# A fused feed-forward and Mamba layer on one core: the convolution is issued behind the y sum of the last chunk, and silu(gate) times up is formed tile by tile from PSUM for groups of four tiles

## The chip, the cores and the metric

The kernel runs on one core of a Trainium2 chip. The metric is the device time of one execution in microseconds (us), from the first instruction to the last. Three executions of the kernel before took 792.63, 794.52 and 795.45 us; the median is 794.52 us.

## The reference

Three layers follow each other on an input of 16 sequences of 256 tokens with 128 features. The first and the third are the same feed-forward layer, whose linear maps quantize both operands to FP4 in blocks of 16; the second is a Mamba layer.

```python
def ffn(x):                                   # fp4(): blockwise max/6 as scale, round to the FP4 grid
    gate = fp4(x) @ fp4(w_gate).T             # 352 columns
    y = fp4(x) @ fp4(w_up).T
    h = silu(gate) * y
    return fp4(h) @ fp4(w_down).T

def mamba(x):
    xi, z = split(x @ in_proj_w.T)            # 256 + 256
    xc = silu(causal_conv(xi, conv_w, 4 taps) + conv_b)
    dt, B, C = projections of xc              # softplus for dt
    h_t = exp(dt * A) * h_{t-1} + (dt * xc) * B ;  y_t = sum_n h_t * C      # 16 states
    return ((y + xc * D) * silu(z)) @ out_proj_w.T

x = x + 0.5 * ffn(layernorm(x))
x = x + mamba(layernorm(x))
x = x + 0.5 * ffn(layernorm(x))
```

## The kernel before, in words

All engines run the same software pipeline, written out by hand: a loop over iterations i from -5 to 19, in which each engine has its own fixed order of work and waits on semaphores. In iteration i the Mamba scan works on sequence i. Its 16 states are 8 chunks c of 2 states j; a scan of state (c, j) is one VectorE (DVE) instruction over 128 x 512 (`scan_state`, L727). Ahead of it ScalarE (ACT) forms the factor dA (L464), either in PSUM (`dA_ps`) or, for the five states (1,1), (2,0), (2,1), (3,0) and (4,0), in SBUF (`dA_sb`); DVE forms dBx once for each chunk (L707) from BC in SBUF and dtx in PSUM. Behind it GpSimd (POOL) multiplies with C (`hC_chunk`, L369: both sources in SBUF), and TensorE (PE) adds the transposed products into y_ps (`sum_states`, L877). Since hC of a chunk comes one chunk later, hC of chunk 7 of sequence i-1 and its y sum (`sum_states(k, -1)`) stand in iteration i.

In the same iteration PE prepares sequence i+1: the z projection (L913) into f_ps, then the four-tap convolution as 8 matmuls into a_ps (L919, semaphore conv_ps). ACT takes both through Silu: zs (L518), then xc (L522), which waits for conv_ps. From xc come B and C (`bc_ps`, L944) and dt (`dt_ps`, L965).

Feed-forward tiles go through four steps in four iterations: start, head, body and end. A body has two tiles of 128 tokens at the beginning and the end of the run, and four in the iterations 3 to 12, where the first layer of one sequence and the third of another go together. In the body PE computes gate and up of each tile into two bank pairs in turn, g_ps/u_ps and f_ps/a_ps (L891, L892; the first tile at the end of the iteration ahead, the others behind `sum_states(k, -1)`, when zs and xc have been taken out of f_ps and a_ps). ACT, behind zs and xc, applies Silu to the gate (L491) and copies up to SBUF (L492). A third tile on PE waits until both have left the banks of the first. DVE, behind scan (4,1), then multiplies `sg` and `up` of the whole group (L774, semaphore h_ready) and takes the maximum of each block of 16 (`block_max`, L693). The quantization of h follows over DVE, POOL (`by_block`, L361) and ACT.

The order of DVE in the stretch that the change touches is this (before):

```python
scan_state(k, 1, 1)
scan_state(k, 2, 0)
dBx_chunk(k, 3)
if k.tail: ...                    # y3 = y_ps * silu(z), L760
scan_state(k, 2, 1)
scan_state(k, 3, 0)
dBx_chunk(k, 4)
```

POOL has in the same stretch, in this order: hC of chunk 7 of the sequence before, h_xn of the group in its last step (L361), hC of chunk 0, x_xn (L361, waits for x_inv, which DVE makes just ahead of scan (1,1)), hC of chunk 1, hC of chunk 2 and so on; each hC waits for both scans of its chunk.

## Time and profile before

| | |
|---|---|
| median of 3 executions | 794.52 us |
| lowest, highest | 792.63, 795.45 us |
| the profiled execution | 794.5 us, its span 792.7 us |
| mean granted TensorE clock of it | 0.879 |
| busy: PE, DVE, ACT, POOL | 585.5, 702.0, 540.2, 564.1 us |

The span is the time from the first to the last instruction of the profiled execution; 1.8 us of its own time lie around it. Busy time is the time in which an engine runs at least one instruction. The granted clock is a share of full speed; 1.0 is 2.4 GHz and 0.5 is 1.2 GHz. A row of the timeline gives start, duration, engine, line, operation, result and sources, the number of instructions that it merges, and in brackets the idle time ahead with what ended it.

### The profile page before, as it was taken

To read this page: it belongs to the slowest core of one execution; us is meant where nothing else is said; L and a number is where in the kernel's file an instruction comes from. 1 tells how busy PE (TensorE), PEld (TensorE's weight loads), DVE (VectorE), ACT (ScalarE), POOL (GpSimd) and SP (SyncE) were. 2 spreads that over 40 slices of the span, in tenths; PEclk is the share of its full clock that TensorE was granted. 3 is DMA by queue.
4 is the path that set the end of the run, shared out by engine and by line. 5 is a ranking of instruction groups with operands and counts; after the bars stand their busy time and mean duration, and the time that the engine had idled before them with its cause. 6 is when DMAs were issued, how large, how long until landed. Compare 5 with 4: busy or idle time off the path is not lost. (4 is left out here: it accounts for less than half of the span.)

```text
span 792.7 us, 9694 instructions
## 1 busy us (share of the span) xinstructions
PE 585.5 (74%) x3095; PEld 459.7 (58%) x3095; DVE 702.0 (89%) x984; ACT 540.2 (68%) x1207; POOL 564.1 (71%) x382
## 2 busy tenths in 40 slices
PE   2667778777778868687787788586877868766555
PEld 1244566666556747576575667475766746656434
DVE  6432999999999999999999999999999999999642
ACT  3554867777777677867767776778677667784452
POOL 4341678686868777878868687777788786888531
PEclk9678888999988979889998989898899989998877
DMA  3004251424141513333232414132323224330000
GB/s 83 1 7 140 81 168 57 164 85 138 64 156 56 173 53 117 110 110 102 105 88 69 160 55 170 56 114 106 105 99 127 62 81 146 136 130 8 1 13 14
DMA packets 30063, 73.58 MB, mean 93 GB/s; under 512 B 3291, under 2 KB 13628, under 8 KB 30012
## 3 DMA queue, kind: packets, MB, share of 16 engines
q1 hardware_dynamic: 29024, 72.53, 27.8%
q8 instruction: 25, 0.41, 0.2%
q10 hardware_dynamic: 988, 0.43, 0.2%
q14 instruction: 26, 0.21, 0.1%
HBM read 70.33 MB, written 2.62 MB: 92 GB/s over the span
## 5 line engine op out<-in xcount | busy, mean ns | idle before, releaser
L369 POOL TENSOR_TENSOR hC<-hs,BC 128x1024 f32<-128x1024 f32 x128 | 359.9, 2812 | 28.7 <-DVE hs L727 27.8
L727 DVE TENSOR_TENSOR_SCAN hs<-dA_ps,dBx 128x512 f32<-128x512 f32 x176 | 211.1, 1207 | 0.0
L464 ACT ACTIVATE dA_ps<-dt,negA 128x255 f32<-128x255 f32 x352 | 151.7, 467 | 44.8 <-DVE hs L727 44.4
L707 DVE TENSOR_TENSOR dBx<-BC,dtx_ps 128x1024 f32<-128x1024 f32 x128 | 152.7, 1193 | 0.0
L877 PE MATMUL y_ps<-ident,hC 128*128 128x128 f32 x1024 | 139.9, 285 | 14.6 <-POOL hC L369 14.6
L877 PEld LDWEIGHTS y_ps<-ident,hC 128*128 128x128 f32 x1024 | 124.3, 148 | 26.5 <-POOL hC L369 16.9
L727 DVE TENSOR_TENSOR_SCAN hs<-dA_sb,dBx 128x512 f32<-128x512 f32 x80 | 110.0, 1406 | 0.0
L891 PE MATMUL f_ps<-wguT,xqT 128*128 128x352 f32 x64 | 33.5, 614 | 56.7 <-ACT xc L522 56.7
L361 POOL TENSOR_TENSOR x_xn<-x_q,x_sc 128x256 f32<-128x256 f32 (+1 forms) x22 | 18.3, 830 | 79.9 <-DVE x_q L632 79.9
L994 PE MATMUL f_ps<-wdT,hqT 128*128 128x128 f32 (+1 forms) x384 | 71.2, 336 | 2.7 <-ACT hqT L499 2.7
L919 PE MATMUL a_ps<-nT,inT 128*128 128x256 f32 x256 | 68.7, 429 | 0.0
L464 ACT ACTIVATE dA_sb<-dt,negA 128x255 f32<-128x255 f32 x160 | 68.4, 496 | 0.0
L898 PE MATMUL f_ps<-ident,h_xn 128*128 128x128 f32 (+1 forms) x128 | 24.1, 299 | 58.9 <-ACT hqT L499 43.6
L994 PEld LDWEIGHTS f_ps<-wdT,hqT 128*128 128x128 f32 (+1 forms) x384 | 64.6, 248 | 5.1 <-ACT hqT L499 4.9
L350 POOL TENSOR_TENSOR f_rstd<-f_mv,eps 128x2 f32<-128x2 f32 (+1 forms) x22 | 22.2, 1009 | 59.9 <-DVE f_mv L688 59.9
L919 PEld LDWEIGHTS a_ps<-nT,inT 128*128 128x128 f32 x256 | 57.4, 224 | 10.9
L898 PEld LDWEIGHTS f_ps<-ident,h_xn 128*128 128x128 f32 (+1 forms) x128 | 14.6, 140 | 67.8 <-ACT hqT L499 48.4
L628 DVE SCALAR_TENSOR_TENSOR h_q<-h_m,h_xn 128x704 f32<-128x704 bf16 (+1 forms) x22 | 34.6, 1573 | 21.0 <-ACT h_m L431 20.9
L891 PEld LDWEIGHTS f_ps<-wguT,xqT 128*128 128x128 f32 x64 | 13.5, 242 | 65.0 <-ACT zs L518 58.9
L361 POOL TENSOR_TENSOR h_xn<-h_q,h_sc 128x704 f32<-128x704 f32 (+1 forms) x22 | 42.6, 1936 | 10.5 <-DVE h_q L632 10.5
L361 POOL TENSOR_TENSOR h_xn<-h,h_inv 128x704 f32<-128x704 f32 (+1 forms) x22 | 42.6, 1934 | 2.6 <-DVE h_inv L622 2.6
L774 DVE TENSOR_TENSOR h<-sg,up 128x704 f32<-128x704 f32 (+1 forms) x22 | 26.7, 1212 | 17.0 <-ACT up L492 17.0
(149 smaller groups left out, 1226.6 us busy)
## 6 DMA issues: line engine op xcount, KB each, us to landing
BC<-bc_rows SPq DMA_DIRECT2D x64, 1024.0 KB, 5.7
fx<-in_L_attn_x_dram SPq DMA_DIRECT2D x16, 128.0 KB, 2.1
out_dram<-yo SPq DMA_DIRECT2D x16, 128.0 KB, 1.9
bc_rows<-bc SPq DMA_DIRECT2D x16, 32.0 KB, 1.5
in_raw<-in_L_attn_in_proj_w_dram ACTq DMA_DIRECT2D x1, 256.0 KB
sg<-in_L_ffn_w_down_dram SPq DMA_DIRECT2D x1, 176.0 KB, 4.2
sg<-in_L_ffn_w_gate_dram SPq DMA_DIRECT2D x1, 128.0 KB, 3.7
sg<-in_L_ffn_w_up_dram SPq DMA_DIRECT2D x1, 128.0 KB, 4.1
```

The lines of the kernel that those rows point to most:

```text
L361: nc.gpsimd.tensor_tensor(blocks(dst), blocks(src), per_block(scale, nb), ALU.mult).then_inc(S[done], 1)
L369: nc.gpsimd.tensor_tensor(hC[b][:], hs[b][:], C.unsqueeze(2).to_broadcast([P, CN, NH, L]), ALU.mult).then_inc(S["hC_ok"], 1)
L464: last = nc.scalar.activation(dst[:, hh, 1:L], dt[p][:, hh, 1:L], ACT.Exp, scale=negA[:, hh, s:s + 1])
L628: nc.vector.scalar_tensor_tensor(q, m, ROUND_HALF, xn, ALU.max, ALU.add).then_inc(S[name + "_t"], 1)
L707: nc.vector.tensor_tensor(dBx[c % 2][:], BC[g][:, 0, at:at + CN, :].unsqueeze(2).to_broadcast([P, CN, NH, L]), dtx_ps[:].unsqueeze(1).to_b ...
L727: nc.vector.tensor_tensor_scan(hs[s][:, j].rearrange(flat), dA.rearrange(flat), dBx[c % 2][:, j].rearrange(flat), 0.0, ALU.mult, ALU.add). ...
L774: nc.vector.tensor_tensor(h[:, ba:bb], sg[:, ba:bb], up[:, ba:bb], ALU.mult).then_inc(S["h_ready"], 1)
L877: last = nc.tensor.matmul(y_ps[:, t, hh * P:(hh + 1) * P], hC[c % RING][:, j, hh, t * P:(t + 1) * P], ident[:], is_transpose=True, start=F ...
L891: nc.tensor.matmul(g[:, 0:FI], lhsT, wguT[:, 0, :], start=True, stop=True)
L898: last = nc.tensor.transpose(hidden_banks[q][0:rows, t * P:(t + 1) * P], h_xn[:, t, r:r + rows], ident[:])
L919: last = nc.tensor.matmul(a_ps[:, hh, :], inT[:, hh * TAPS + q, :], nT[:, q:q + L], start=(q == 0), stop=(q == TAPS - 1))
L994: nc.tensor.matmul(f_ps[:, t, :], hqT[0:rows, q, t * P:(t + 1) * P], wdT[0:rows, q, :], start=(q == 0), stop=False)
```

## The change

It has three parts.

1. On PE the convolution moves from behind the z projection to behind `sum_states(k, -1)`, in every iteration that prepares a sequence.
2. In the iterations with a body of four tiles (`k.full`), ACT no longer copies up. DVE multiplies each tile's `sg` with up in PSUM in an instruction of its own, 128 x 352 (`h_tile`): tile 0 between scan (1,1) and scan (2,0), tile 1 behind dBx of chunk 3, tile 2 behind scan (3,0), tile 3 behind dBx of chunk 4. This instruction now counts u_evac, on which PE waits before it reuses a bank pair.
3. In these iterations the product of the whole group is gone, and the block maximum waits for u_evac alone. With a body of two tiles the product stays as it was, on a smaller buffer `up`.

```diff
--- before.py
+++ after.py
@@ -108,7 +108,7 @@
         x_m = sb("x_m", [P, NT, DM], BF16)
         xqT = sb("xqT", [P, NT * P])
         sg = sb("sg", [P, NT, FI])
-        up = sb("up", [P, NT, FI])
+        up = sb("up", [P, TS, FI])
         h = sb("h", [P, NT, FI])
         h_am, h_sc, h_inv = (sb(f"h_{n}", [P, NT, HB]) for n in ("am", "sc", "inv"))
         h_xn, h_q = (sb(f"h_{n}", [P, NT, FI]) for n in ("xn", "q"))
@@ -216,6 +216,8 @@
             def __init__(self, i):
                 self.i, self.n, self.par = i, i % RING, i % 2
                 self.start, self.head, self.body, self.end = (tiles(i - q) for q in range(4))
+
+                self.full = self.body == (0, NT)
                 self.norm = 0 <= i + 2 < NSEQ
                 self.prep = 0 <= i + 1 < NSEQ
                 self.tail = 1 <= i <= NSEQ
@@ -228,6 +230,10 @@
             def seq(self, c):
 
                 return self.i + c // NC
+
+        def pairs(i):
+
+            return sum(Work(q).body is not None and not Work(q).full for q in range(FIRST, i + 1))
 
         def run(iteration, setup):
 
@@ -489,7 +495,8 @@
                 act.wait_ge(S["gu_ps"], tiles_before(k.i - 2) + (t - k.body[0] + 1))
                 g, u = gu_banks[(t - k.body[0]) % 2]
                 nc.scalar.activation(sg[:, t, :], g[:, 0:FI], ACT.Silu).then_inc(S["g_evac"], 1)
-                nc.scalar.copy(up[:, t, :], u[:, 0:FI]).then_inc(S["u_evac"], 1)
+                if not k.full:
+                    nc.scalar.copy(up[:, t - k.body[0], :], u[:, 0:FI]).then_inc(S["u_evac"], 1)
 
             def hidden_piece(k, q):
 
@@ -728,6 +735,14 @@
                                              dBx[c % 2][:, j].rearrange(flat), 0.0, ALU.mult, ALU.add
                                              ).then_inc(S["scan_ok"], 1)
 
+            def h_tile(k, q):
+
+                if not k.full:
+                    return
+                t = k.body[0] + q
+                dve.wait_ge(S["g_evac"], tiles_before(k.i - 2) + (q + 1))
+                nc.vector.tensor_tensor(h[:, t, :], sg[:, t, :], gu_banks[q % 2][1][:, 0:FI], ALU.mult).then_inc(S["u_evac"], 1)
+
             def iteration(k):
                 i, n, pr = k.i, k.n, preps(k.i)
                 if k.start:
@@ -752,8 +767,10 @@
                     scales(x_am[:, a:b], x_sc[:, a:b], x_inv[:, a:b], "x", F)
                 scan_state(k, 1, 1)
 
+                h_tile(k, 0)
                 scan_state(k, 2, 0)
                 dBx_chunk(k, 3)
+                h_tile(k, 1)
                 if k.tail:
 
                     dve.wait_ge(S["y_acc"], chunks(i - 1, NC - 1))
@@ -762,17 +779,22 @@
                 scan_state(k, 2, 1)
 
                 scan_state(k, 3, 0)
+                h_tile(k, 2)
                 dBx_chunk(k, 4)
+                h_tile(k, 3)
                 scan_state(k, 3, 1)
 
                 scan_state(k, 4, 0)
                 dBx_chunk(k, 5)
                 scan_state(k, 4, 1)
                 if k.body:
-                    dve.wait_ge(S["g_evac"], tiles_before(i - 2) + (bb - ba))
                     dve.wait_ge(S["u_evac"], tiles_before(i - 2) + (bb - ba))
-                    nc.vector.tensor_tensor(h[:, ba:bb], sg[:, ba:bb], up[:, ba:bb], ALU.mult).then_inc(S["h_ready"], 1)
-                    block_max(h_am[:, ba:bb], h[:, ba:bb], "h_ready", "h_amax", BF)
+                    if not k.full:
+                        dve.wait_ge(S["g_evac"], tiles_before(i - 2) + (bb - ba))
+                        nc.vector.tensor_tensor(h[:, ba:bb], sg[:, ba:bb], up[:], ALU.mult).then_inc(S["h_ready"], 1)
+                        dve.wait_ge(S["h_ready"], pairs(i))
+                    nc.vector.tensor_reduce(h_am[:, ba:bb].rearrange("p t b -> p (t b)"), blocks(h[:, ba:bb]), AX.X, ALU.max,
+                                            apply_absolute_value=True).then_inc(S["h_amax"], 1)
 
                 scan_state(k, 5, 0)
                 dBx_chunk(k, 6)
@@ -914,14 +936,15 @@
                                                 nT[:, TAPS - 1 + t * P:TAPS - 1 + (t + 1) * P],
                                                 inT[:, NH * TAPS:, :].rearrange(flat), start=True, stop=True)
                     last.then_inc(S["z_ps"], 1)
+
+
+                sum_states(k, -1)
+                if k.prep:
                     for hh in range(NH):
                         for q in range(TAPS):
                             last = nc.tensor.matmul(a_ps[:, hh, :], inT[:, hh * TAPS + q, :], nT[:, q:q + L],
                                                     start=(q == 0), stop=(q == TAPS - 1))
                     last.then_inc(S["conv_ps"], 1)
-
-
-                sum_states(k, -1)
                 if k.body:
 
                     if k.prep:
```

**DVE, iteration 3, the first with four tiles, from scan (1,1) on.** The number behind hs is the chunk modulo 4; dA_sb and dA_ps tell where the factor lies. Before:

```order
L727 SCALAR_TENSOR_TENSOR hs1<-dA_sb1_1,dBx1 128x512
L727 SCALAR_TENSOR_TENSOR hs2<-dA_sb2_0,dBx0 128x512
L707 TENSOR_TENSOR dBx1<-BC1,dtx_ps 128x1024
L760 TENSOR_TENSOR y3<-y_ps,zs2 128x512
L727 SCALAR_TENSOR_TENSOR hs2<-dA_sb2_1,dBx0 128x512
L727 SCALAR_TENSOR_TENSOR hs3<-dA_sb3_0,dBx1 128x512
L707 TENSOR_TENSOR dBx0<-BC2,dtx_ps 128x1024
L727 SCALAR_TENSOR_TENSOR hs3<-dA_ps0,dBx1 128x512
```

With the change:

```order
L734 SCALAR_TENSOR_TENSOR hs1<-dA_sb1_1,dBx1 128x512
L744 TENSOR_TENSOR h<-sg,u_ps 128x352
L734 SCALAR_TENSOR_TENSOR hs2<-dA_sb2_0,dBx0 128x512
L714 TENSOR_TENSOR dBx1<-BC1,dtx_ps 128x1024
L744 TENSOR_TENSOR h<-sg,a_ps 128x352
L777 TENSOR_TENSOR y3<-y_ps,zs2 128x512
L734 SCALAR_TENSOR_TENSOR hs2<-dA_sb2_1,dBx0 128x512
L734 SCALAR_TENSOR_TENSOR hs3<-dA_sb3_0,dBx1 128x512
L744 TENSOR_TENSOR h<-sg,u_ps 128x352
L714 TENSOR_TENSOR dBx0<-BC2,dtx_ps 128x1024
L744 TENSOR_TENSOR h<-sg,a_ps 128x352
L734 SCALAR_TENSOR_TENSOR hs3<-dA_ps0,dBx1 128x512
```

Four products (L744) that read u_ps or a_ps in PSUM stand between the scans; the first lies between scan (1,1) and scan (2,0), which stood next to each other.

**DVE, iteration 3, the end of the same stretch.** Before:

```order
L707 TENSOR_TENSOR dBx1<-BC2,dtx_ps 128x1024
L727 SCALAR_TENSOR_TENSOR hs0<-dA_ps1,dBx0 128x512
L774 TENSOR_TENSOR h<-sg,up 128x1408
L693 TENSOR_REDUCE h_am<-h 128x88
L727 SCALAR_TENSOR_TENSOR hs1<-dA_ps0,dBx1 128x512
```

With the change:

```order
L734 SCALAR_TENSOR_TENSOR hs0<-dA_sb4_0,dBx0 128x512
L714 TENSOR_TENSOR dBx1<-BC2,dtx_ps 128x1024
L734 SCALAR_TENSOR_TENSOR hs0<-dA_ps1,dBx0 128x512
L796 TENSOR_REDUCE h_am<-h 128x88
L734 SCALAR_TENSOR_TENSOR hs1<-dA_ps0,dBx1 128x512
```

The one product over 1408 columns ahead of the maximum is gone; the rows around it stand as before.

**PE, iteration 3, from the y sum of chunk 6 to the gate and up matmuls.** Before:

```order
L877 MATMUL y_ps<-ident,hC2 128x128 x8
L913 MATMUL f_ps<-inT,nT 128x256 x2
L919 MATMUL a_ps<-nT,inT 128x256 x8
L877 MATMUL y_ps<-ident,hC3 128x128 x8
L891 MATMUL f_ps<-wguT,xqT 128x352
L892 MATMUL a_ps<-wguT,xqT 128x352
```

With the change:

```order
L899 MATMUL y_ps<-ident,hC2 128x128 x8
L935 MATMUL f_ps<-inT,nT 128x256 x2
L899 MATMUL y_ps<-ident,hC3 128x128 x8
L945 MATMUL a_ps<-nT,inT 128x256 x8
L913 MATMUL f_ps<-wguT,xqT 128x352
L914 MATMUL a_ps<-wguT,xqT 128x352
```

The 8 matmuls of the convolution stood between the z projection and the y sum of hC3 (chunk 7), and now stand between that sum and the gate matmul.

## Rows read from the trace of the kernel before

**Rows 1.** page: busy time by engine; granted clock in 40 slices
```profile
PE 585.5 (74%) x3095; PEld 459.7 (58%) x3095; DVE 702.0 (89%) x984; ACT 540.2 (68%) x1207; POOL 564.1 (71%) x382
...
PEclk9678888999988979889998989898899989998877
```

**Rows 2.** windows, 300 to 400 us: five engines' busy time, clock, DMA
```profile
300.00:400.00 100.00, 79.41 (x474) 64.46 (x473) 97.60 (x120) 73.86 (x163) 77.89 (x44) 0.93 0.33 112
```

**Rows 3.** groups by line and form, DVE and ACT: busy, mean ns
```profile
L727 DVE TENSOR_TENSOR_SCAN hs<-dA_ps,dBx 128x512 f32<-128x512 f32 x176 | 211.1, 1207 | 0.0
...
L727 DVE TENSOR_TENSOR_SCAN hs<-dA_sb,dBx 128x512 f32<-128x512 f32 x80 | 110.0, 1406 | 0.0
...
L774 DVE TENSOR_TENSOR h<-sg,up 128x1408 f32<-128x1408 f32 x10 | 15.9, 1594 | 0.0
...
L760 DVE TENSOR_TENSOR y<-y_ps,zs 128x512 f32<-128x512 f32 x16 | 10.8, 678 | 1.7 <-PE y_ps L877 1.7
...
L492 ACT COPY up<-u_ps 128x352 f32<-128x352 f32 x32 | 14.7, 460 | 0.0
```

**Rows 4.** timeline, iteration 5, PE and POOL round the convolution
```profile
280.97 1.95 PE L913 MATMUL f_ps<-inT,nT 128*128 128x256 f32 x4 [1.33 <-ACT nT L599]
...
282.71 4.53 PE L919 MATMUL a_ps<-nT,inT 128*128 128x256 f32 x16
...
283.69 2.37 POOL L369 TENSOR_TENSOR hC<-hs,BC 128x1024 f32<-128x1024 f32 x1
...
287.08 1.03 PE L877 MATMUL y_ps<-ident,hC 128*128 128x128 f32 x8
```

**Rows 5.** windows of iteration 5 with the granted clock (seventh figure)
```profile
280.90:284.40 3.50, 3.43 (x8) 2.75 (x9) 3.50 (x4) 1.97 (x6) 3.28 (x5) 0.53 0.00 0
291.40:298.10 6.70, 5.67 (x10) 3.45 (x11) 6.70 (x6) 2.99 (x9) 5.46 (x3) 0.50 0.00 0
```

**Rows 6.** timeline, the convolution in iterations 4 and 8
```profile
239.36 5.71 PE L919 MATMUL a_ps<-nT,inT 128*128 128x256 f32 x16
...
412.79 3.62 PE L919 MATMUL a_ps<-nT,inT 128*128 128x256 f32 x16
```

**Rows 7.** timeline, iteration 5, DVE, ACT and POOL round the scans
```profile
288.56 2.35 POOL L369 TENSOR_TENSOR hC<-hs,BC 128x1024 f32<-128x1024 f32 x1
...
289.32 1.64 DVE L619 TENSOR_SCALAR x_inv<-x_am 128x32 f32<-128x32 f32 x1
...
291.26 3.09 DVE L727 TENSOR_TENSOR_SCAN hs<-dA_sb,dBx 128x512 f32<-128x512 f32 x2
...
291.45 0.83 ACT L522 ACTIVATE xc<-a_ps,conv_bt 128x256 f32<-128x256 f32 x2
291.48 1.78 POOL L361 TENSOR_TENSOR x_xn<-f_n,x_inv 128x512 f32<-128x512 f32 x1 [0.57 <-DVE x_inv L622]
292.17 0.47 ACT L491 ACTIVATE sg<-g_ps 128x352 f32<-128x352 f32 x1
...
293.23 3.28 POOL L369 TENSOR_TENSOR hC<-hs,BC 128x1024 f32<-128x1024 f32 x1
...
294.27 1.19 DVE L707 TENSOR_TENSOR dBx<-BC,dtx_ps 128x1024 f32<-128x1024 f32 x1
...
295.38 0.68 DVE L760 TENSOR_TENSOR y<-y_ps,zs 128x512 f32<-128x512 f32 x1
...
295.98 2.72 DVE L727 TENSOR_TENSOR_SCAN hs<-dA_sb,dBx 128x512 f32<-128x512 f32 x2
```

**Rows 8.** timeline, iteration 5, the group's product and its maximum
```profile
304.23 1.59 DVE L774 TENSOR_TENSOR h<-sg,up 128x1408 f32<-128x1408 f32 x1
...
305.86 1.62 DVE L693 TENSOR_REDUCE h_am<-h 128x88 f32<-128x1408 f32 x1
```

**Rows 9.** waits: who waited for whom, total us, times, longest
```profile
DVE dtx_ps L804 <- ACT dt L585: 9.4, 8, 2.8
...
PEld y_ps L872 <- DVE y L760: 11.8, 8, 5.0
```

## The prediction

> **What bounds the kernel now.** I read the page first. Of the engines DVE is busy longest, 702 of 792.7 us [rows 1], and the windows show where its idle time is not: between 300 and 400 us it is busy 97.6 of 100 us, ACT 74, POOL 78, PE 79 [rows 2]. So in the middle of the run whatever DVE executes or waits for is paid in full, and work taken off ACT or PE brings nothing by itself.
>
> DVE's busy time also holds waits that no idle column shows. The groups by form give them: a scan whose factor lies in PSUM takes 1207 ns, the same scan with both sources in SBUF 1406 ns [rows 3]. The timeline of iteration 5 tells why [rows 7]. POOL's hC runs from 288.56 to 290.91, and the tiny x_inv (32 columns) that DVE starts at 289.32 ends at 290.96, with it. The two scans (1,1) and (2,0), 3.09 us from 291.26, should take 2.4; the second ends at 294.35, one scan (1.2) behind the end of POOL's x_xn at 293.26. Then POOL's hC of chunk 1, which starts at 293.23, takes 3.28 instead of 2.35, and scan (2,1), issued at 295.98, waits for its end at 296.51: the pair takes 2.72. Whoever of the two is at work on SBUF makes the other wait to the end of its instruction. L760, which reads PSUM and one SBUF source, shows nothing of this: it starts at 295.38 while hC runs and takes 0.68, its mean.
>
> The second thing to see is what the convolution has to meet. In iteration 5 it runs from 282.71 to 287.24 and the y sum behind it to 288.11 [rows 4]; ACT takes xc out at 291.45 and the Silu of tile 0 ends at 292.64 [rows 7]. Nothing waits for the convolution today.
>
> **The change, part by part.** Times are iteration 5's; the ten iterations with four tiles repeat them closely, except that in the first ACT stands over 1 us later against the scans.
>
> *The convolution's new place.* The y sum needs hC of chunk 7, which ends at 286.06 [rows 4]. The z projection ends at 282.92, so PE now stands still for 3.1 us where it ran the convolution, then does the sum, then the convolution. At the clock's high level that is 1.03 for the sum [rows 4] and 3.62 [rows 6]: end at 290.7, 0.75 ahead of ACT's need. At the low level, taken as twice these, 2.1 and 7.2: end at 295.4, 3.9 late. The clock decides. In iteration 5 it was at the low level (0.53) from 280.9 to 284.4 [rows 5], behind an idle 1.33 us, and rose while z and convolution ran without a gap. A second time it was low from 291.4 to 298.1 (0.50), behind PE's wait for xc, from 288.11 to the end of xc at 292.28 [rows 4, 7]. Now an idle stretch of 3.1 us follows a z projection that is short and often low already, so I expect the sum and the first part of the convolution at the low level and the rest at the high one. The nearest rows for such a mixture are the convolutions of 4.53 and 5.71 us [rows 4, 6]. I take 1.9 for the sum and 5.1, the middle of the two: end at 293.1, **1.6 us late**.
>
> *The first product.* ACT's order is zs, xc, Silu of tile 0, so the Silu ends at 292.64 + 1.6 = 294.2. DVE, free behind scan (1,1) at about 292.45, waits there. Queued behind it is scan (2,0). Before, that scan stood waiting when x_xn ended at 293.26 and went first. Now POOL finds nobody there and starts hC of chunk 1 at 293.23, unblocked 2.35 us, to 295.58. The product (reads PSUM, is not blocked) runs 294.25 to 294.7, and scan (2,0) waits until about 295.5 and ends at 296.65 in place of 294.35: **+2.3 us**. The lateness itself costs nothing more up to about 2.3 us late, since POOL holds the scan anyway.
>
> *The stretch behind.* dBx 1.1, product of tile 1 0.43, y3 0.6: scan (2,1) starts at 298.8, when POOL has nothing left (hC of chunk 2 needs this scan), and ends at 299.95. Before it ended at 295.98 + 2.72 - 1.13 = 297.57. So at this point still +2.35: the second product is hidden in a wait that is gone. Products 2 and 3 add 0.43 each.
>
> *What a product takes.* L760 has the same form with 512 columns: 678 ns [rows 3], and the next instruction starts 0.60 us behind its start (295.38, 295.98) [rows 7]. With 160 columns fewer at 1.1 ns a column (1594 ns for 1408 [rows 3]) that is 0.43 from start to start. Bounds: 0.43, and 0.51 if each paid its whole duration. The Trainium skill (VectorE: DVE Perf Modes, the section on the TRN2 errata) charges a fixed part per instruction, 58 cycles from SBUF and 120 from PSUM, and advises tiles of 512 elements or more: it speaks against four products of 352. As an estimate by that page they take 1.97 us and the one product 1.53, 0.44 more a group, 3 us more in the sum than by my start-to-start distances.
>
> *The product of the group.* L774 goes: from 304.23 to the maximum's start at 305.86, **-1.63** [rows 8].
>
> *ACT's four copies* go, 4 x 0.46 a group [rows 3]. ACT is not the bound; here it waits for the convolution longer than this. Cost and gain 0.
>
> *The chain to dt.* PE now waits for product 1 ahead of the fourth tile, for product 2 ahead of bc and for product 3 ahead of the dt matmul; against DVE's own place this chain (xc, bc, dt) comes 0.4 to 0.7 us later, while gate and up, at the low level in iteration 5 [rows 5], may then run at the high one. DVE waits for dt already: 9.4 us in 8 waits [rows 9], four of them in these ten iterations. Bounds: -0.5 (warmer matmuls) to +0.7 for each of the four; I take +0.3, 1.2 in all. Elsewhere the wait has room.
>
> *Iterations that prepare a sequence but have two tiles* (six): no product waits for ACT, and PE waits there for y3 anyway (11.8 us in 8 waits [rows 9]). Bounds 0 to +1 each for the four that have a y sum to wait for; I take 0.
>
> **Sum.** A group: +2.35 + 0.43 + 0.43 - 1.63 = +1.6; ten groups +16; dt +1.2: +17. The profiled execution has 794.5 us (span 792.7 and 1.8 around it), equal to the median of 794.52. That gives **811.5 us**. The least that a measurement of this kernel can tell from no change is about 0.3%, 2.4 us.
>
> **The rivals.**
>
> *A, the convolution is in time.* If the clock is high, it ends at 290.7, the Silu of tile 0 at 292.64, the first product at about 293.15, 0.1 us before x_xn ends. Scan (2,0) is then first as before, product 0 is hidden in its wait, product 1 in that of scan (2,1), and a group costs 0.15 + 0.86 - 1.63 = -0.6. Nine groups (the first had its Silu over 1 us later and pays the +1.6): -4, hence **790**; dt waits may take 2 of it back. It decides at a Silu 0.15 us late. For it: 0.75 us of slack at the high clock. Against it: the clock fell behind 1.33 us of idle time here, and the margin on POOL is a tenth of a us. The Trainium skill (TensorE: Matmul & The Clock Gate, on HAM oscillation) ties the fall to long gaps between groups of matmuls; if 3.1 us counts as a short gap, this rival holds and the time is its 790. Chance 0.16.
>
> *B, half and half.* The clock differs from group to group, as in 4.53, 5.71 and 3.62; if half of the groups are in time: 5 x 1.6 - 5 x 0.6 = +5, **799.5**. Chance 0.08. With an even smaller cost of the lost turn it could end within 0.3%.
>
> *C, the dt chain is the new bound.* If each of ten groups also waits 0.4 us for dt and the four two-tile iterations pay 1 us: 811.5 + 4 + 4 = **819**. Chance 0.07.
>
> *D, the lost turn does not happen*, because POOL and DVE share differently than the rows suggest, but the convolution is late: DVE waits 1.8 us for the Silu, of which 0.8 was waited before: +1.0 + 4 x 0.43 - 1.63 = +1.1 a group, **806**. It lies in the forecast's side. Chance 0.1.
>
> **How the numbers follow.** The forecast has 0.59, A 0.16, B 0.08, C 0.07, D 0.1. Its own range is 806 to 817 (0.5 us more or less a group). The range of 797 to 820 takes in B, C and D and leaves out A and little more. Faster: 0.16 from A and 0.01 from B; same: 0.05 from B; slower: the rest.
>
> **What would show it.** Right: ACT waits for conv_ps ahead of xc in these ten iterations; DVE shows idle time ahead of the first 352-column product; hC of chunk 1 takes 2.4 instead of 3.28 us and scan (2,0) about 2 us; the pair (2,1), (3,0) takes 2.4; granted clock low in front of the moved convolution. Wrong: the convolution takes 3.6 us and ends ahead of ACT's zs, or scan (2,0) keeps its place ahead of hC. A time under 797 would mean that most groups are in time.

## The result, and the profile after

The changed kernel takes **821.88 us** (median of 4 runs, 818.34 to 822.9) against 793.88 (4 runs, 792.63 to 795.45) for the kernel before on the same chip: a ratio of 1.0346, 95% interval 1.0327 to 1.0365. It is slower by 28 us, where the prediction said 17, and lies 2 us above the range. An execution more than 1.5% above the fastest of its kernel is left out of the ratios; below this concerns one of four of e4.

In what follows S is the start of scan (1,1), the first scan behind x_inv, in an iteration, and times are given from it; it was 291.26 in iteration 5 of the kernel before [rows 7]. A group is one of the ten iterations with four tiles (3 to 12), and its period is the time from its S to the next. The page of the changed kernel, busy time by engine and the granted clock in 40 slices:

```profile
PE 597.5 (73%) x3095; PEld 465.5 (57%) x3095; DVE 700.9 (85%) x1014; ACT 528.2 (64%) x1167; POOL 542.4 (66%) x382
...
PEclk9658879898988989889998999797988989988787
```

DVE's busy time is what it was (702.0 [rows 1]) in a span 28.4 us longer. So the whole loss is DVE standing still. The waits of DVE say for what (who waited for whom, total us, times, longest us):

```profile
DVE dtx_ps L826 <- ACT dt L592: 16.6, 10, 2.7
DVE h L744 <- ACT sg L497: 16.6, 10, 3.6
...
DVE p_bn L690 <- ACT yo L587: 2.8, 3, 1.0
```

The ten waits of the first product, 16.6 us, are new. The waits for dt were 9.4 in 8 [rows 9]; they are 16.6 in 10, with 2.8 more for p_bn just ahead of them. The timeline of iteration 7 (S = 389.84), PE, ACT, DVE and POOL from the y sum to scan (2,0); a row gives start, duration, engine, line, operation, number of instructions, and in brackets the idle time ahead with its cause:

```profile
384.68 1.97 PE L899 MATMUL y_ps<-ident,hC 128*128 128x128 f32 x8 [3.00 <-POOL hC L375]
386.44 4.33 PE L945 MATMUL a_ps<-nT,inT 128*128 128x256 f32 x16
```
```profile
390.81 0.84 ACT L529 ACTIVATE xc<-a_ps,conv_bt 128x256 f32<-128x256 f32 x2 [0.69 <-PE a_ps L945]
391.54 0.46 ACT L497 ACTIVATE sg<-g_ps 128x352 f32<-128x352 f32 x1
```
```profile
389.84 1.16 DVE L734 TENSOR_TENSOR_SCAN hs<-dA_sb,dBx 128x512 f32<-128x512 f32 x1
392.04 0.52 DVE L744 TENSOR_TENSOR h<-sg,u_ps 128x352 f32<-128x352 f32 x1 [1.04 <-ACT sg L497]
392.48 2.77 DVE L734 TENSOR_TENSOR_SCAN hs<-dA_sb,dBx 128x512 f32<-128x512 f32 x1
```
```profile
390.07 1.78 POOL L367 TENSOR_TENSOR x_xn<-f_n,x_inv 128x512 f32<-128x512 f32 x1 [0.57 <-DVE x_inv L629]
391.81 2.35 POOL L375 TENSOR_TENSOR hC<-hs,BC 128x1024 f32<-128x1024 f32 x1
```

This is the forecast's picture. PE stands idle 3.00 us, the sum takes 1.97 (forecast 1.9), the convolution 4.33 and ACT waits for it. The window from just ahead of the sum shows the low level of the clock there (0.51 as the seventh figure):

```profile
384.40:387.80 3.40, 3.12 (x12) 2.85 (x13) 3.40 (x4) 3.40 (x10) 3.40 (x3) 0.51 0.63 205
```

Across the groups the convolution takes 4.2 to 5.7 us, and the Silu of tile 0 ends at S + 2.03 to 3.20 (4.76 in the first group), where S + 1.38 was in time. DVE waits, POOL's hC of chunk 1 finds the port free and takes 2.35 instead of 3.28 [rows 7], and scan (2,0), issued at S + 2.64, ends at S + 5.41. From iteration 4 to 11 it ends at S + 5.40, where it was S + 3.09 (in iteration 12 at S + 4.97, where it was S + 2.65). Scan (5,0) starts at S + 17.69 instead of S + 16.14: **+1.55** a group, of the forecast's +1.6.

What was not forecast comes behind. Iteration 10 has the forecast's group and nothing more: dtx at S + 27.69, period 45.05. Iterations 6, 7 and 8 have dtx at S + 30.6 and a period of 47.5 to 47.9. The rows that tell the two apart are windows, with the granted clock as the seventh figure: of iteration 7, 8.3 to 11.7 and 21.9 to 27.2 behind S, then of iteration 10, 8.3 to 11.7 and 20.3 to 24.0 behind S, again the time of its down sums (the matmuls of L1017 and L1019):

```profile
398.10:401.50 3.40, 3.40 (x17) 3.21 (x15) 3.40 (x5) 1.75 (x2) 2.90 (x1) 0.50 0.00 0
411.70:417.00 5.30, 5.30 (x35) 5.26 (x34) 5.25 (x7) 1.90 (x5) 5.18 (x3) 0.68 0.13 54
539.40:542.80 3.40, 3.33 (x24) 2.43 (x23) 3.40 (x5) 2.02 (x3) 2.93 (x1) 1.00 0.00 0
551.40:555.10 3.70, 3.70 (x35) 3.66 (x34) 3.70 (x8) 1.93 (x6) 2.02 (x2) 1.00 0.07 25
```

TensorE is at its low level (0.50 is 1.2 GHz) at the first place in iteration 7 and for most of the second (0.68), and at neither in iteration 10; its 17 matmuls in the first window stand against 24. Its timeline in iteration 7 shows what went ahead of each fall, and the second stretch itself; the last row is the fourth tile in iteration 10:

```profile
396.94 0.83 PE L913 MATMUL f_ps<-wguT,xqT 128*128 128x352 f32 x2 [2.53 <-DVE h L744]
...
410.43 0.64 PE L920 MATMUL f_ps<-ident,h_xn 128*96 128x128 f32 x4 [2.27 <-ACT hqT L506]
...
411.78 1.61 PE L1017 MATMUL f_ps<-wdT,hqT 128*128 128x128 f32 x6
...
413.61 1.49 PE L1017 MATMUL f_ps<-wdT,hqT 128*128 128x128 f32 x6
...
417.04 1.02 PE L1030 MATMUL a_ps<-sp_lost,minus_ident 128*128 128x512 f32 x2
...
538.20 0.83 PE L913 MATMUL f_ps<-wguT,xqT 128*128 128x352 f32 x2 [1.49 <-DVE h L744]
```

The first stretch lies behind PE's 2.53 us of waiting for DVE's product 1 ahead of the fourth tile; that wait is new (19.7 us in the ten groups). Its length differs: product 1 ends at the same time in iterations 4 to 11, so the earlier the convolution ends and lets PE through the tiles ahead, the longer PE then stands. The clock fell behind waits of 2.43 to 2.67 us in all four groups that have them (iterations 6 to 9), and behind 0.98 to 1.87 us in none of the other six.

The second stretch lies behind 2.27 us of waiting for hqT. This wait is in all ten groups (2.49 in the first) and in those of the kernel before too, and the clock fell behind it in six of ten in both kernels; before, DVE waited at most 0.8 us for dt in any group. It needs no first stretch: here it comes in iterations 6 to 8 with one and in 5, 11 and 12 without, and iteration 9 has the first alone. The down sums, which take 3.64 us in iteration 10, from 551.51 to the start of the dt sum (L1030) at 555.15, take 5.26 in iteration 7, from 411.78 to 417.04, and the dt sum, queued behind them, starts at S + 27.2 instead of S + 24.0. DVE pays at the end of it, two rows of its timeline in iteration 7:

```profile
417.93 0.49 DVE L690 BATCH_NORM_STATS2 p_bn<-x 128x6 f32<-128x128 f32 x2 [0.98 <-ACT yo L587]
...
420.51 0.70 DVE L826 TENSOR_TENSOR dtx_ps<-a_ps,xc 128x512 f32<-128x512 f32 x1 [1.80 <-ACT dt L592]
```

The ten periods together are 26.7 us longer than before, of 28.4 in the span: ten times 1.55, 1.0 more in the first group, and about 10 for dt.

### The profile page after: what moved, and what is told of

Same layout as the page of the kernel before. It is cut to its first block and busy times, and to the rows that moved or that the text cites. A ratio compares the mean times of both kernels' runs of the same rounds, so it can differ in the third digit from the quotient of the medians.

```text
span 821.1 us, 9674 instructions
## 1 busy us (share of the span) xinstructions
PE 597.5 (73%) x3095; PEld 465.5 (57%) x3095; DVE 700.9 (85%) x1014; ACT 528.2 (64%) x1167; POOL 542.4 (66%) x382
## 3 DMA queue, kind: packets, MB, share of 16 engines
q1 hardware_dynamic: 29024, 72.53, 27.2%
## 5 line engine op out<-in xcount | busy, mean ns | idle before, releaser
L375 POOL TENSOR_TENSOR hC<-hs,BC 128x1024 f32<-128x1024 f32 x128 | 337.8, 2639 | 71.1 <-DVE hs L734 70.2
L899 PE MATMUL y_ps<-ident,hC 128*128 128x128 f32 x1024 | 153.9, 303 | 52.2 <-POOL hC L375 52.2
L899 PEld LDWEIGHTS y_ps<-ident,hC 128*128 128x128 f32 x1024 | 133.9, 157 | 70.7 <-POOL hC L375 62.4
L945 PE MATMUL a_ps<-nT,inT 128*128 128x256 f32 x256 | 74.7, 457 | 0.0
L1017 PE MATMUL f_ps<-wdT,hqT 128*128 128x128 f32 (+1 forms) x384 | 70.4, 333 | 2.7 <-ACT hqT L506 2.7
L945 PEld LDWEIGHTS a_ps<-nT,inT 128*128 128x128 f32 x256 | 60.9, 244 | 11.2
L1017 PEld LDWEIGHTS f_ps<-wdT,hqT 128*128 128x128 f32 (+1 forms) x384 | 64.1, 247 | 5.3 <-ACT hqT L506 5.1
L920 PE MATMUL f_ps<-ident,h_xn 128*128 128x128 f32 (+1 forms) x128 | 24.5, 302 | 58.5 <-ACT hqT L506 43.2
L913 PE MATMUL f_ps<-wguT,xqT 128*128 128x352 f32 x64 | 28.6, 531 | 39.8 <-ACT xc L529 20.1
L635 DVE SCALAR_TENSOR_TENSOR h_q<-h_m,h_xn 128x704 f32<-128x704 bf16 (+1 forms) x22 | 32.5, 1477 | 23.0 <-ACT h_m L437 23.0
L497 ACT ACTIVATE sg<-f_ps 128x352 f32<-128x352 f32 x32 | 14.9, 467 | 51.6 <-PE a_ps L914 51.6
L913 PEld LDWEIGHTS f_ps<-wguT,xqT 128*128 128x128 f32 x64 | 10.9, 206 | 52.5 <-issue 38.6
```

The source lines that it names most:

```text
L375: nc.gpsimd.tensor_tensor(hC[b][:], hs[b][:], C.unsqueeze(2).to_broadcast([P, CN, NH, L]), ALU.mult).then_inc(S["hC_ok"], 1)
L635: nc.vector.scalar_tensor_tensor(q, m, ROUND_HALF, xn, ALU.max, ALU.add).then_inc(S[name + "_t"], 1)
L899: last = nc.tensor.matmul(y_ps[:, t, hh * P:(hh + 1) * P], hC[c % RING][:, j, hh, t * P:(t + 1) * P], ident[:], is_transpose=True, start=F ...
L913: nc.tensor.matmul(g[:, 0:FI], lhsT, wguT[:, 0, :], start=True, stop=True)
L920: last = nc.tensor.transpose(hidden_banks[q][0:rows, t * P:(t + 1) * P], h_xn[:, t, r:r + rows], ident[:])
L945: last = nc.tensor.matmul(a_ps[:, hh, :], inT[:, hh * TAPS + q, :], nT[:, q:q + L], start=(q == 0), stop=(q == TAPS - 1))
```

## The experiments

Ratios are to the kernel before, timed beside each run on the same chip (medians of it 793.96 to 795.12).

**1 and 2, the two halves of the change.** e1 puts the convolution back and keeps the four products; e2 is the kernel before with the convolution moved alone.

```diff
 e1: the changed kernel             e2: the kernel before
+    (conv) behind z_ps              -    (conv) behind z_ps
     sum_states(k, -1)                    sum_states(k, -1)
-    (conv) if k.prep                +    (conv) if k.prep
```

> The convolution goes back behind the z projection; the product stays tile by tile from PSUM. Theory (the convolution comes late at the low clock, so DVE's first product waits for the Silu and scan (2,0) loses its turn to POOL's hC): the Silu of tile 0 then ends 1.4 us behind the start of scan (1,1) as in the kernel before, the product is done 0.1 us before x_xn ends, scan (2,0) ends about 3.2 us behind scan (1,1)'s start, and the time is 788 to 794 us. If the tenth of a us is not enough and the turn is still lost: about 810 us. Rival (the four products and PE's waits for them cost by themselves, wherever the convolution stands): over 812 us, with scan (2,0) in its old place.

Measured: 794.85, ratio 1.0002 [0.9991, 1.0014].

> The kernel before with only the convolution moved; ACT still copies up and DVE multiplies the whole group behind scan (4,1). Theory: the convolution is late here too (4.2 to 5.7 us long, xc 0.6 to 2 us later against the scans), but nothing on DVE waits for the first Silu, gate and up run at the high clock, and the time is 792 to 797 us. Rival (the late xc delays the chain to dt by itself): DVE waits over 1 us for dt in most groups, 800 to 810 us.

Measured: 797.49, ratio 1.0037 [1.0021, 1.0053]. By itself the product costs nothing and the moved convolution 3 us, the two together 28 us: the loss is in their meeting. In e1 nine groups keep the turn (scan (2,0) ends at S + 3.09, in the last at 2.71, and hC takes 3.28 again) and scan (5,0) starts 0.5 to 0.75 us earlier than before; this gain is then waited away at dtx (waits for dt 14.5 us in 11). Only the first group, whose Silu ends at S + 2.58, loses the turn. In e2 the stretch up to scan (5,0) is that of before, 16.14, and seven groups wait 1.1 to 1.3 us for dt, without the products. Their dt matmuls are not later than in the kernel before: they start at S + 10.9 to 11.1, where it was S + 8.7 to 12.0. But in all seven TensorE is at its low level from about S + 17.4 to 20.9, behind its wait of 2.27 us for hqT and into the down sums.

**3, the turn given back by the order of DVE.** The convolution stays moved; scan (2,0) goes ahead of product 0.

```diff
-                h_tile(k, 0)
                 scan_state(k, 2, 0)
+                h_tile(k, 0)
```

> The changed kernel with the first product behind scan (2,0) instead of ahead of it. Theory: the scan keeps its turn (ends 3.1 us behind scan (1,1)'s start, hC of chunk 1 takes 3.3 us), the first product then finds its Silu done or nearly so, PE gets its banks about 2 us earlier than in the changed kernel, and the chain to dt follows: 792 to 799 us. Rival (PE's wait for DVE's products costs the time): still over 808 us, with dt waits as in the changed kernel.

Measured: 801.98, ratio 1.0079 [1.0054, 1.0104]. One line gives 20 of the 28 us back. The six executions lie apart, two at 797.6 and 797.8 and four at 801.8 to 802.3, and the profile is of the one of 797.58; what made the others 4 us longer no trace shows. Scan (2,0) ends at S + 3.09 (in the last group 2.65) and hC takes 3.28 in every group. What stays in it is dt: waits of 1.2 to 1.3 us in five groups.

**4, a warmer convolution.** Six more matmuls into a_ps behind the z projection, whose result the convolution overwrites, so that PE does not stand idle:

```diff
                     last.then_inc(S["z_ps"], 1)
+                    for q in range(6):
+                        nc.tensor.matmul(a_ps[:, 0, :], inT[:, q, :], nT[:, q % TAPS:q % TAPS + L],
+                                         start=(q == 0), stop=(q == 5))
```

> The changed kernel with 6 extra matmuls of the convolution's size into a_ps between the z projection and the y sum of chunk 7 (their result is overwritten by the real convolution), so that PE does not stand still while hC is awaited. Theory: the clock stays high ahead of the moved convolution, which then takes 3.6 us and ends near 0.1 to 0.5 us ahead of ACT's need; Silu of tile 0 at 1.4 us behind the start of scan (1,1); if the product is done in time 788 to 796 us, if the turn is lost by a tenth of a us about 806 to 812 us. Rival (the clock has nothing to do with it): the convolution is as late as in the changed kernel or later, 821 us or more.

Measured: 804.98 (median of 800.08, 804.98 and 806.09; a fourth execution took 815.66), ratio 1.0110 [1.0058, 1.0162]. The convolution now takes 3.62 us in every iteration. In six groups the Silu ends at S + 1.37 or 1.38, or earlier, and the turn is kept; in the others it ends at S + 1.51 to 3.37 and the turn is lost. That gives the point of decision. Of this kernel, DVE in iteration 7 (S = 383.19) and then in iteration 8 (S = 430.98):

```profile
384.73 0.52 DVE L744 TENSOR_TENSOR h<-sg,u_ps 128x352 f32<-128x352 f32 x1 [0.38 <-ACT sg L497]
385.17 3.41 DVE L734 TENSOR_TENSOR_SCAN hs<-dA_sb,dBx 128x512 f32<-128x512 f32 x1
...
432.38 0.52 DVE L744 TENSOR_TENSOR h<-sg,u_ps 128x352 f32<-128x352 f32 x1 [0.24 <-ACT sg L497]
432.82 1.25 DVE L734 TENSOR_TENSOR_SCAN hs<-dA_sb,dBx 128x512 f32<-128x512 f32 x1
```

and POOL's hC of chunk 1 in the same two:

```profile
385.16 2.34 POOL L375 TENSOR_TENSOR hC<-hs,BC 128x1024 f32<-128x1024 f32 x1
...
432.95 3.27 POOL L375 TENSOR_TENSOR hC<-hs,BC 128x1024 f32<-128x1024 f32 x1
```

In iteration 7 the scan comes at S + 1.98, 0.01 behind POOL's start, and takes 3.41 us; in iteration 8 it comes at S + 1.84, 0.13 ahead, and takes 1.25. A Silu 0.14 us later costs 2.3 us. The Trainium skill (SBUF — State Buffer, "Who interferes with whom") describes the port pair of VectorE and GpSimd as a lock that one of them holds for a whole instruction; the two pairs of rows agree, and 0.14 us between the two scans decides who comes first.

**5, both products ahead.** Product 1 also ahead of scan (2,0), so that PE has its bank sooner.

```diff
                 h_tile(k, 0)
+                h_tile(k, 1)
                 scan_state(k, 2, 0)
...
-                h_tile(k, 1)
```

> The changed kernel with the second product right behind the first, both ahead of scan (2,0), so that PE gets the bank pair of tile 1 about 2.5 us earlier. Theory (PE's idle wait for the second product, and the low clock behind it, make dt late): scan (2,0) still loses its turn (ends about 5.4 us behind scan (1,1)'s start, the second product stands in that wait), but PE does not stand still ahead of the fourth tile, the chain to dt comes 1.5 to 3 us earlier and DVE's waits for dt and for x1 fall from 13 us to under 5: 805 to 812 us. Rival (dt is late because the convolution is): waits for dt stay as in the changed kernel, 816 to 822 us.

Measured: 821.80, ratio 1.0344 [1.0313, 1.0375], as the changed kernel. PE no longer waits for product 1, and its low stretch behind the fourth tile is gone in all groups: this is the direct trial of what makes that stretch. In five groups dt is in time; in the other five the stretch under the down sums is there. But DVE waits for two Silus, 28.8 us in 20 waits, and the one took what the other gave.

**6 to 8, more room ahead of dtx.** Scan (7,0) goes ahead of dtx: e6 in the changed kernel, e7 in the kernel before, e8 in e1, there with product 0 behind scan (2,0) in the first group.

```diff
+                scan_state(k, 7, 0)
                 if k.prep:
                     (dtx)
-                scan_state(k, 7, 0)
```

> The changed kernel with scan (7,0) ahead of dt times x instead of behind it, so that DVE has 1.2 us of other work while dt is awaited. Theory (11 us of the 27 are DVE's waits for dt): about 1.2 us less in each of the nine or ten groups that wait, 808 to 813 us. Rival (the dt wait only takes the place of a later wait of DVE for POOL or for h_m): 818 to 822 us.

Measured: 819.00, ratio 1.0315 [1.0288, 1.0343].

> The same exchange in the kernel before. DVE waits there 0.4 to 0.7 us for dt in four groups, 0.8 to 1.8 us in three of the iterations with two tiles. Theory: up to 5 us less, 789 to 793 us. Rival (what is saved returns as a wait of h_q for POOL's port or for h_m): 794 to 795 us.

Measured: 797.94, ratio 1.0051 [1.0033, 1.0070].

> The product tile by tile with the convolution in its old place, the same exchange of scan (7,0), and in iteration 3 alone the first product behind scan (2,0). Theory: the kernel with the convolution back gained 0.7 us a group up to the maximum of h and gave it back in waits for dt of about 1.2 us; with these covered and iteration 3 mended (1.5 us) 781 to 788 us. Rival (as above): 792 to 795 us.

Measured: 798.02, ratio 1.0037 [1.0014, 1.0059]. The waits for dt shrink to 5.2, 3.2 and 5.3 us, and those of h_q for ACT's h_m grow, to 28.6 in e6 (23.0 in the changed kernel) and 26.8 in e7 (20.9 before). ACT makes h_m behind dt, so a late dt sum holds both: an exchange on DVE only chooses where it waits. This fell as a remedy, and turned the search to PE, where the lateness is made. The first group's turn was mended as expected (scan (2,0) ends at S + 3.09).

**9 and 10, PE's waits filled.** e9 adds four gate matmuls, overwritten by the fourth tile's own, in PE's wait for product 1. e10 also adds two 128x512 matmuls of a zero tile into y_ps ahead of the third piece of hidden work, in PE's wait for hqT. Each zero matmul adds nothing to the sum.

```diff
+                if q == 3:
+                    pe.wait_ge(S["g_evac"], tiles_before(j) + 3)
+                    for _ in range(4):
+                        nc.tensor.matmul(g_ps[:, 0:FI], xqT[:, t * P:(t + 1) * P], wguT[:, 0, :],
+                                         start=True, stop=True)
...
+                if k.end and k.has_chunk(1):
+                    for _ in range(2):
+                        nc.tensor.matmul(y_ps[:].rearrange(flat), ident[:], nought[:], start=False, stop=False)
                 if k.end:
                     pe.wait_ge(S["h_evac"], (feeds(i - 3) - 1) * NF + 1)
                     hidden_piece(k, 2)
```

> The changed kernel with four gate matmuls more, whose results the fourth tile's own gate matmuls overwrite, in the stretch in which TensorE waits for the first product ahead of the fourth tile's up sum (4.56 to 7.10 us behind the start of scan (1,1)). Theory, that the late dt comes from TensorE's low clock behind its waits: the low stretch at 8 to 12 us goes, the groups that had two (about 47.5 us long) have one and last about 45.9, and the time is 812 to 818 us, against 822. Rival, that the extra wait for dt belongs to ScalarE's or VectorE's order alone: the clock rises and VectorE still waits 1.7 us for dt in the same groups, the time stays at 820 to 824.

Measured: 827.98, ratio 1.0429 [1.0399, 1.0459], worse than both expectations. The stretch at S + 8 to 12 is at full clock, and still dtx comes at S + 30.5 to 30.8 in six groups. The row of the added matmuls, iteration 7 of e9 (S = 389.04), with the fourth tile behind them:

```profile
395.61 2.63 PE L910 MATMUL g_ps<-wguT,xqT 128*128 128x352 f32 x8 [0.55 <-ACT sg L497]
398.08 0.76 PE L917 MATMUL f_ps<-wguT,xqT 128*128 128x352 f32 x2
```

They run up to S + 9.0, where the fourth tile began at S + 7.1: a flaw of the experiment, which holds the dt matmuls (first one at S + 14.1 to 14.4 in these six groups, where 12.7 is early) as long as the low stretch had. So e9 tells nothing on the price of the first stretch; that the second one (0.50 under the down sums) comes without it, in just these six groups, and dt is late there, it does tell.

> The kernel of the run before this one, with two 128x512 matmuls more that add nothing to y_ps, ahead of TensorE's third piece of hidden work, where it waits about 18.3 to 20.6 us behind the start of scan (1,1). Theory: the low stretch at 21 to 25 us goes too, no group waits for dt much over 0.5 us, each full group lasts about 45 to 45.3 us, and the time is 806 to 813 us, near the forecast's sum of 811.5, with the lost turn (scan (2,0) ending at 5.4) unchanged. Rival: the added matmuls delay the sum of the states and dt by their own length as much as the clock gives, and the time stays within 3 us of the run before it.

Measured: 810.67, ratio 1.0223 [1.0197, 1.0250]. With the second wait filled as well the down sums take 3.64 us in every group with four tiles of them (4 to 12), four of the ten have a period of 45.04 to 45.06, and the lost turn is unchanged.

**11 and 12, the same filling where the turn is kept.** e11 is the kernel before with the two zero matmuls; e12 is e1 with them, and with product 0 behind scan (2,0) in the first group.

> The kernel before with the two 128x512 matmuls that add nothing, at the same place. Theory: its own waits for dt, 9.4 us in eight groups, sit behind the same low stretches, and go at least by half: 788 to 792 us. Rival: these waits are the order's, the time is 794 to 797.

Measured: 792.90, ratio 0.9991 [0.9979, 1.0003]. The periods of groups 3 to 10 were 43.49 to 43.85 and are 43.47 to 43.54, and no group has a low stretch between S + 7 and S + 30. The waits for dt are 6.2 us instead of 9.4, of which two of these groups still have 0.4 each, and the ten periods together are only 2 us shorter. The difference is too small for the measurement to tell.

> The changed kernel with the convolution back ahead of the sum, the first group's product behind scan (2,0), and the two matmuls that add nothing. Theory: with the turn kept in all ten groups and dt in time, a group lasts 42.7 us as it did in the three groups of the first experiment that had no low stretch behind 5 us, and the time is 784 to 789 us, faster than both kernels. Rival: dt is bound by ScalarE's order and waits as before, 794 to 797 us.

Measured: 789.95, ratio 0.9952 [0.9937, 0.9967]: **faster than both kernels**, 0.5% against the kernel before, and just above the expected 784 to 789. Periods of iterations 4 to 11 are 42.1 to 43.7. The turn is kept in nine groups, the first among them (scan (2,0) ends at S + 3.09), and lost in iteration 12, where it ends at S + 4.96.

**13, the second wait alone.** The changed kernel with the two zero matmuls and without the four of e9.

> The changed kernel with only the two 128x512 matmuls that add nothing, ahead of the third piece of hidden work (the four gate matmuls of the earlier runs are out, since they lay on the way of the dt matmuls themselves and held them 1.3 us). Theory: what made dt late is a sum of two low stretches, each with a price: the second one, under the down sums, costs 1.0 to 1.6 us in five groups and goes here (down sums 3.62 us instead of 4.6 to 5.2), the first one, at 8 to 12 us, costs 1.5 us in four groups and stays. So the dt sum starts at 24.0 us in the groups without the first one and at about 25.5 in those with it (27.1 before), and the time is 813 to 818 us. Rival: both fall away together, since the one sets where the other lies, and the time is 809 to 812; or the dt sum still starts at 27, and the time is 820 to 824.

Measured: 808.29, ratio 1.0178 [1.0157, 1.0200]. Two matmuls of 0.9 us each take 13.6 us off the changed kernel, more than expected (813 to 818) and nearest to the rival's 809 to 812. The windows of it, of iteration 7 (S = 384.01), which has neither stretch, and of iteration 8 (S = 429.08), which has the first alone:

```profile
391.80:395.20 3.40, 3.32 (x23) 2.40 (x21) 3.40 (x4) 1.75 (x2) 2.43 (x1) 1.00 0.00 0
404.30:408.00 3.70, 3.70 (x35) 3.66 (x34) 3.70 (x8) 1.94 (x6) 2.01 (x2) 1.00 0.57 229
437.40:440.80 3.40, 3.40 (x17) 3.22 (x15) 3.40 (x6) 1.75 (x2) 2.96 (x1) 0.50 0.00 0
450.90:454.70 3.80, 3.80 (x36) 3.76 (x35) 3.80 (x7) 1.95 (x6) 3.65 (x3) 1.00 0.15 58
```

Of the groups 3 to 10, the six without a low stretch between S + 5 and S + 30 have a period of 45.05 to 45.07, the two with the first stretch 45.94 and 45.95. PE's timeline in iteration 8 shows that the wait for hqT is now 0.55 us, with the filling (L1010) ahead of it:

```profile
447.24 1.88 PE L1010 MATMUL y_ps<-nought,ident 128*128 128x512 f32 x4
449.67 0.64 PE L922 MATMUL f_ps<-ident,h_xn 128*96 128x128 f32 x4 [0.55 <-ACT hqT L508]
```

So the prices are: no low stretch, 0 us beyond the 45.05 of iteration 10; the first one alone, dt matmuls 1.55 us later and the period 0.9 longer; the second one alone, 0.9 as well (iteration 5 of the changed kernel, 45.97); both, the period 2.5 to 2.8 longer. The first stretch was in four groups and is in two, which was not expected. The rows agree with what was said above of its wait: it fell behind 2.53 and 2.76 us, and not behind 1.47 to 2.41 us in the other eight groups. The number of such groups is not the filling's work alone: e6, without filling and with the changed kernel's order up to there, has three (2.45 to 2.60 us).

**14, the turn in the last group.** e12 with product 0 behind scan (2,0) in iteration 12 too.

> The fastest kernel so far (convolution back, two filling matmuls) with the first product behind scan (2,0) in the last group of four tiles as well, where the turn was still lost (scan (2,0) ended 4.96 us behind the start of scan (1,1)). Theory, that the lost turn has the price that it has in the full groups: scan (2,0) ends at 2.65 there, and 1.0 to 1.6 us go, 788 to 789 us. Rival: dt or h_m is what this group waits for, and the time stays at 790.

Measured: 790.12, ratio 0.9945 [0.9928, 0.9963]. Scan (2,0) ends at S + 2.65 and the period falls from 43.12 to 41.24 us, more than expected. But iteration 13 takes 39.06 instead of 38.23, with dtx 0.8 later, and the time does not move beyond its scatter. Why the rest is given back is not shown.

**15, the convolution moved, turn kept, PE filled.** e3 with the two zero matmuls.

> The changed kernel, convolution behind the sum, with the first product behind scan (2,0) and the two filling matmuls. Theory: with the turn kept and the down sums at full clock, nothing is left of the loss: dt waits of 1.1 to 1.2 us in five groups go, and 802 becomes 793 to 797 us. Rival: the move of the convolution makes dt late by itself, whatever the clock, and the time stays at 800 to 803.

Measured: 793.59, ratio 0.9997 [0.9986, 1.0009]. Periods of iterations 3 to 10 are 43.2 to 44.0, and in none of the ten groups is dt more than 0.3 us late. With the turn and the clock under the down sums both mended, nothing of the 28 us is left, although the convolution is as late as in the changed kernel. Against e12, which has the same filling and its convolution in the old place, 3.6 us remain.

## Why the prediction was off

Step by step, in its own terms:

- *The convolution's new place*: right. The low clock behind the idle 3 us, a sum of 1.97 (taken 1.9), a convolution of 4.2 to 5.7 (taken 5.1), the Silu 0.65 to 1.8 us late in nine groups (taken 1.6), more in the first.
- *The first product* and *the stretch behind*: right in mechanism and size. +2.3 at scan (2,0), +2.35 at scan (2,1), +1.55 a group at scan (5,0). e1, e3 and e4 show that the turn is the cause: wherever it is kept, by an early convolution or by the order on DVE, these 2.3 us are gone. The first group paid 2.6, since its Silu, which ended at S + 2.6 with the convolution in its old place, ends at S + 4.76, past the end of the time that POOL holds the scan anyway; the text named this group in rival A, but the sum gave it +1.6.
- *What a product takes*: 0.44 from start to start (392.04, 392.48), 507 to 509 ns long; taken 0.43 and 0.51. The next instruction starts ahead of the product's end. The dearer estimate, 0.49 us a product by the Trainium skill (VectorE: DVE Perf Modes, the section on the TRN2 errata), is near the product's length and too much for its cost here.
- **The chain to dt: this step failed.** It was sized +0.3 us for four groups, 1.2 in all, with a bound of +0.7. Each against the same group before and beyond +1.55 (in the first group +2.6), the periods grew by nothing in three groups, by 0.5 to 1.0 in four and by 2.1 to 2.5 in three: 10 us in all, 9 more than forecast. The step had seen that PE would wait for product 1 ahead of the fourth tile, but had counted this as a delay of 0.4 to 0.7 us and the matmuls behind it as perhaps warmer. It left out two things: the wait is up to 2.7 us long, because product 1 stands behind the blocked scan (2,0); and an idle stretch on PE is paid again in clock, though this very kernel's rows 5 had shown it at two other places, and the prediction had used it for the convolution. The step also did not look at the other low stretch, under the down sums behind PE's wait for hqT: in the kernel before DVE waited at most 0.8 us in a group with it, and in a chain that is later against DVE it costs 0.9 us of a period by itself and more together with the first. In iteration 7 the two stretches bring the dt sum 1.5 and 1.6 us late. e5 takes the first wait away and the first stretch goes in all groups; e13 takes most of the second wait away, the second stretch goes in all groups, and the time is 808.3, 2 us under the sum without its dt term (810.5).
- *Iterations with two tiles*: 0 was about right. Outside the ten periods the span grew by 1.7 us.
- *Rival C*, dt as the new bound, had this place and the nearest time, 819, but for another reason (0.4 us in every group and 4 us in the iterations with two tiles) and with a chance of 0.07, too low. Rival A's point of decision, a Silu 0.15 us late, was nearly right: e4 puts it between 0 and 0.13 us behind the time of before.

The price of the first stretch rests on the groups that have it and those that do not, since e9, meant to measure it, put a delay of its own in its place. The cause of the 28 us is shown for the whole, by e15; how the 10 us of dt divide between the two stretches is worked out from periods. The Trainium skill (TensorE: Matmul & The Clock Gate, "A second HAM failure mode: psum-queue depth-cycling") says that a TensorE which often stands idle for short times between groups of matmuls can lose its clock too, not only one with a long gap. The rows agree: here falls came behind waits of 2.27 and 2.53 us among short groups of matmuls, and shortening the one of 2.27 to 0.55 us by matmuls that compute nothing kept the clock in all ten groups.

## What to carry to other kernels

Where two engines take turns at a port, an operation that waits for a third engine must not stand ahead of the one that holds the place in the queue: put the blocked operation first and the product that reads PSUM behind it; one such exchange was worth 20 us here. When a change makes TensorE wait, price the wait twice, once as a delay and once in the clock of the matmuls behind it, and ask who is queued behind those. And where such a wait lies in every pass of the critical path, idle TensorE time may be filled with matmuls that compute nothing: two of them in each pass were worth 13.6 us in the changed kernel, though in the kernel before no more than its scatter.

## What was not expected of the hardware

A scan that comes 0.01 us behind POOL's instruction takes 3.41 us, one that comes 0.13 ahead of it 1.25; in e4 six groups fell clearly on the one side and four on the other. TensorE fell to its low level behind waits of 2.27 and 2.53 us within a busy iteration, and a wait of 0.55 us at one of these places left it high. The wait of 2.27 us was the same in nine groups and the clock fell behind it in six; which groups these are, no run here explains. A late convolution, which costs DVE, also shortens PE's next wait, and the groups with the latest Silus kept the clock there. And the kernels were not additive: two halves of a change at +0.0% and +0.4% gave +3.5% together.
